# A four-layer graph network on one core: three kinds of 256x256 turns moved from TensorE to VectorE blocks and DMA

### What is the reference?

```python
def L0(x, W, a, beta, adj):                     # attention
    h = x @ W
    e = leaky_relu((h @ a[:F])[:, :, None] + (h @ a[F:])[:, None, :], 0.2) * adj
    return elu(softmax(e, axis=2) @ h + beta * h)

def L1(x, adj, Wq, Wk, Wv):                     # relation
    rel = adj.T * ((x @ Wq.T) @ (x @ Wk.T).T)
    return (rel / norm(rel, axis=2)) @ (x @ Wv.T)

def L2(x, adj, weight, bias):                   # graph convolution, degree-normed adj
    return norm_adj @ (x @ weight) + bias

def L3(h, adj, w3, u3, w4, w5, u5):             # gated recurrence, T = 3
    for _ in range(3):
        a = adj @ h;  av = concat([a, a])
        z = sigmoid(av @ w3.T + b3 + h @ u3.T + bu3)
        r = sigmoid(av @ w4.T + b4 + h @ u3.T + bu3)
        hv = tanh(av @ w5.T + b5 + (r * h) @ u5.T + bu5)
        h = (1 - z) * h + z * hv
    return h

for layer in (L0, L1, L2, L3):
    x = layernorm(x + layer(x, ...))
```

### Which lines change?

The turn of x1 and of x3 (all groups but the first) and the turn of the last h (all groups but the last) leave TensorE. VectorE transposes each 32x32 block on its own partitions (`x1_blocks`, `x3_blocks`, `h_blocks`, one instruction for a whole 256x256 matrix), and 16 DMAs on SyncE's queue (`regroup`), each 32 partitions x 4 chunks of 32 f32, carry the blocks to the partitions where they belong: x1 into `rel`, x3 into `hT`, the last h into `YO`. ScalarE no longer copies x3's turn out of PSUM. The statistics use one semaphore in place of two, keep and gain share one, the five orders of the engines are new, the loop begins at group 4 in place of 5, and 37 clock-holding products stand in place of 42. The core of the diff, without the other changed orders:

```diff
+        Q = P // 32
+        MOVES = 16 * Q * Q
+
+        def blocks_by_target(t):
+
+            return flat(t).rearrange("p (j a b n) -> p b a j n", j=Q, a=2, b=2)
+
+        def blocks(t):
+            return flat(t).rearrange("p (b a j n) -> p b a j n", j=Q, a=2, b=2)
...
+            def regroup(dst, src, landed):
+
+                for q in range(Q):
+                    for j in range(Q):
+                        to = dst[j * 32:j * 32 + 32, :, :].rearrange("p a (b q n) -> p (a b) q n", q=Q, n=32)
+                        of = flat(src)[q * 32:q * 32 + 32, j * P:j * P + P].rearrange("p (c n) -> p c n", n=32)
+                        sp.dma_start(to[:, :, q, :], of).then_inc(landed, 16)
+
+            def x1_regroup(g, b):
+                s = f[b]
+                sp.wait_ge(s["x1_blocks"], g)
+                sp.wait_ge(s["front_psum"], in_bank(g - 1, "relT"))
+                sp.wait_ge(s["rel_hi"], g)
+                sp.wait_ge(s["rel_lo"], g)
+                regroup(rel[b], SQ[b], s["x1_landed"])
+
+            def x3_regroup(g, b):
+
+                sp.wait_ge(h[b]["x3_blocks"], g)
+                sp.wait_ge(h[b]["h_blocks"], g)
+                regroup(hT[b], hv[b], h[b]["hT_landed"])
+
+            def h_regroup(g, b):
+
+                stored, copied = 16 * g, g + 1
+                once(sp, f[b]["stored"], stored)
+                sp.wait_ge(h[b]["h_blocks"], copied)
+                regroup(YO[b], keep[b], h[b]["hN_landed"])
...
-                at(4, store, 1)
-                at(2, keep_x3, 1)
+                at(2, x3_regroup, 1)
+                at(3, h_regroup, 1)
                 at(2, keep_x3, 0)
                 at(0, load_x, 1)
+                at(1, x1_regroup, 1)
                 at(3, store, 0)
+                at(2, keep_x3, 1)
+                at(1, x3_regroup, 0)
+                at(2, h_regroup, 0)
+                at(0, x1_regroup, 0)
+                at(3, store, 1)
 
             def last_turns():
 
-                store(G - 4, 1); store(G - 3, 0); keep_x3(G - 2, 1); store(G - 3, 1); keep_x3(G - 2, 0)
-                keep_x3(G - 1, 0); store(G - 2, 0); store(G - 2, 1); keep_x3(G - 1, 1); store(G - 1, 0)
...
                 s = f[b]
                 first(pe, g, c["matrix_lo"], made(("u3", "w4")[b]))
                 pe.wait_ge(s["x1_ready"], 2 * g + 2)
+                transpose_tiles(pF[b], X1[b]).then_inc(s["front_psum"], 1)
+
+            def l1_y(g, b):
+                s = f[b]
+                first(pe, g, c["matrix_lo"], made("gqk"))
                 once(pe, s["y_ready"], 2 * g)
-                transpose_tiles(pF[b], X1[b]).then_inc(s["front_psum"], 1)
-
-            def l1_y(g, b):
-                s = f[b]
-                first(pe, g, c["matrix_lo"], made("gqk"))
                 pe.wait_ge(s["part_hi"], parted(g, "xT1"))
                 pe.wait_ge(s["part_lo"], parted(g, "xT1"))
                 product(pF[b], gqk, xT[b], N).then_inc(s["front_psum"], 1)
...
             def x3_to_T(g, b):
                 first(pe, g, c["matrix_lo"], made("u5"))
                 pe.wait_ge(f[b]["x3_ready"], 2 * g + 2)
-                once(pe, h[b]["yo_ready"], g)
                 transpose_tiles(pA[b], XH[b]).then_inc(h[b]["state_psum"], 1)
 
             def aggregate(g, b, t, adj):
                 pe.wait_ge(h[b]["hN_hi"], 3 * g + t + 1)
                 pe.wait_ge(h[b]["hN_lo"], 3 * g + t + 1)
-                pe.wait_ge(h[b]["hT_taken"], g + 1)
+                first(pe, g, h[b]["hT_landed"], 1)
+                if t == 0:
+                    once(pe, h[b]["hv_ready"], 6 * g)
...
             def x1T_hi(g, b):
                 s = f[b]
-                act.wait_ge(s["front_psum"], in_bank(g, "xT1"))
-                copy(flat(xT[b][0]), pF[b][:, :]).then_inc(s["part_hi"], 1)
+                if isinstance(g, int) and g == 0:
+                    act.wait_ge(s["front_psum"], in_bank(g, "xT1"))
+                    copy(flat(xT[b][0]), pF[b][:, :]).then_inc(s["part_hi"], 1)
+                    return
+                act.wait_ge(s["x1_landed"], MOVES * g)
+                act.wait_ge(s["front_psum"], in_bank(g - 1, "out2"))
...
             def take_x3_T(g, b):
                 act.wait_ge(h[b]["state_psum"], in_state(g, 0, "x3T"))
-                copy(flat(hT[b]), pA[b][:, :]).then_inc(h[b]["hT_taken"], 1)
+                copy(flat(hT[b]), pA[b][:, :]).then_inc(h[b]["hT_landed"], 1)
 
             def take_x3_N(g, b):
                 act.wait_ge(f[b]["x3_ready"], 2 * g + 2)
-                once(act, h[b]["state_psum"], 10 * g - 2)
+                once(act, h[b]["state_psum"], 8 * g)
                 copy(flat(hN[b][0]), flat(XH[b])).then_inc(h[b]["hN_hi"], 1)
 
             def take_x3_hi(g, b):
-                act.wait_ge(h[b]["hT_taken"], g + 1)
+                if isinstance(g, int) and g == 0:
+                    act.wait_ge(h[b]["hT_landed"], 1)
+                else:
...
+            def x1_blocks(g, b):
+
+                dve.wait_ge(f[b]["x1_ready"], 2 * g + 2)
+                dve.wait_ge(f[b]["norm_ready"], 2 * g)
+                dve.transpose(blocks_by_target(SQ[b]), blocks(X1[b])).then_inc(f[b]["x1_blocks"], 1)
+
             def x1T_lo(g, b):
                 s = f[b]
                 dve.wait_ge(s["part_hi"], parted(g, "xT1"))
-                lo(flat(xT[b][1]), pF[b][:, :], flat(xT[b][0])).then_inc(s["part_lo"], 1)
+                whole = pF[b][:, :] if isinstance(g, int) and g == 0 else flat(rel[b])
...
+            def x3_blocks(g, b):
+
+                dve.wait_ge(f[b]["x3_ready"], 2 * g + 2)
+                dve.wait_ge(h[b]["h_new"], 3 * g)
+                dve.transpose(blocks_by_target(hv[b]), blocks(XH[b])).then_inc(h[b]["x3_blocks"], 1)
+
+            def h_blocks(g, b):
+
+                dve.wait_ge(h[b]["h_new"], 3 * g + 3)
+                dve.transpose(blocks_by_target(keep[b]), blocks(hT[b])).then_inc(h[b]["h_blocks"], 1)
+
...
             def kept(g, b, t):
 
                 dve.wait_ge(h[b]["z_ready"], 2 * (3 * g + t + 1))
+                if t == 0:
+                    once(dve, h[b]["hN_landed"], MOVES * g)
                 dve.scalar_tensor_tensor(flat(keep[b]), flat(tz[b]), -1.0, flat(hT[b]), ALU.add,
...
             def residual3(g, b):
+                dve.wait_ge(f[b]["xr_copied"], 16 * g + 16)
+                if not (isinstance(g, int) and g == G - 1):
+                    dve.wait_ge(h[b]["hN_landed"], MOVES * g + MOVES)
+                    dve.tensor_tensor(flat(YO[b]), flat(YO[b]), flat(XR[b]), ALU.add).then_inc(h[b]["yo_ready"], 1)
+                    return
                 dve.wait_ge(h[b]["state_psum"], in_state(g, 2, "hN"))
-                dve.wait_ge(f[b]["xr_copied"], 16 * g + 16)
                 once(dve, f[b]["stored"], 16 * g)
                 dve.tensor_tensor(flat(YO[b]), pA[b][:, :], flat(XR[b]), ALU.add).then_inc(h[b]["yo_ready"], 1)
...
-            l0_s2_rows(0, 1); hold_clock(pF[1], 6); l0_turn(0, 0); turn_matrix("u3")
-            hold_clock(pF[1], 12); l0_attend(0, 0); l0_turn(0, 1); l0_project(0, 0)
...
-            hold_clock_after_flag(14); x1_to_T(0, 0); turn_matrix("w34")
...
+            turn_matrix("wv"); hold_clock(pF[1], 12); turn_matrix("u3"); hold_clock(pF[1], 7); l0_turn(0, 0); turn_matrix("w4"); l0_attend(0, 0); l0_turn(0, 1)
+            l0_project(0, 0); turn_matrix("w34"); l0_attend(0, 1); hold_clock_after_wv(9); l0_project(0, 1); x1_to_T(0, 0); turn_flags()
```

More of the change, by code:

```diff
@@ L191, in in_state @@
         def in_state(g, t, what):
-            return 10 * g + 3 * t + dict(x3T=1, a=2, hv=3, hN=4)[what]
+            return 8 * g + 3 * t + dict(x3T=1, a=2, hv=3, hN=4)[what]
         def in_gate(g, t, what):
@@ L203, in in_bank @@
         def in_bank(g, what):
-            return len(BANK) * g + BANK.index(what) + 1
+            return (len(BANK) - 1) * g + BANK.index(what) + 1
         def parted(g, what):
@@ L415, in hold_clock, with hold_clock_after_wv @@
                               skip_group_check=True)
-            def hold_clock_after_flag(products):
-                pe.wait_ge(c["adj_flag"], 1)
+            def hold_clock_after_wv(products):
+                pe.wait_ge(c["matrix_lo"], made("wv"))
                 hold_clock(pR[1], products)
@@ L666, in merged @@
-                    at(2, candidate_a, 0, 1)
-                    at(2, candidate_rh_hi, 0, 1)
-                    at(2, candidate_rh_lo, 0, 1)
-                    at(2, x3_to_T, 1)
                     at(1, l1_relation, 0)
                     at(1, l0_turn, 1)
+                    at(2, candidate_rh_hi, 0, 1)
+                    at(1, l1_turn_rel, 0)
+                    at(2, candidate_rh_lo, 0, 1)
+                    at(1, l0_attend, 1)
+                    at(1, l1_out, 0)
+                    at(0, l0_s2_rows, 0)
@@ L689, in merged @@
+                    at(2, candidate_a, 0, 2)
                     at(1, l2_aggregate, 0, adj)
-                    at(2, gate_r, 0, 2)
+                    at(2, gate_z, 0, 2)
```

(192 more changed lines are left out.)

680 lines of the change are left out of this document (255 added, 425 removed).

### What does the profiler show before the change?

One profiled execution on the slowest core, in us unless ns is written; L12 is line 12 of the kernel. 1 busy time (PEld: TensorE's weight loads), 2 busy tenths in 40 slices (PEclk: granted clock), 3 DMA queues, 4 the chain that ended last, 5 costly groups with the idle time before them and its releaser, 6 DMA issues.

```text
span 1279.3 us, 29428 instructions
## 1 busy us (share of the span) xinstructions
PE 1242.5 (97%) x10515; PEld 1232.9 (96%) x10515; DVE 1032.0 (81%) x2469; ACT 894.1 (70%) x2027; POOL 413.8 (32%) x714
## 2 busy tenths in 40 slices
PE   4899999999999999999999999999999999999996
PEld 4799999999999999999999999999999999999996
DVE  6888888767888888888888888888888888877864
ACT  4776777667767677676776777677677777776654
POOL 1342323322342333425223342423334232333310
PEclk9999999999999999999999999999999999999998
DMA  5000010000100010000000000000010000000001
GB/s 148 18 26 18 1 34 9 26 17 18 34 17 16 16 33 16 16 23 26 16 16 19 31 16 16 16 33 16 16 33 16 16 16 33 25 0 18 34 2 34
DMA packets 27141, 30.09 MB, mean 24 GB/s; under 512 B 3280, under 2 KB 22224, under 8 KB 27088
## 3 DMA queue, kind: packets, MB, share of 16 engines
q1 hardware_dynamic: 27088, 29.37, 7.0%
HBM read 12.59 MB, written 8.39 MB: 16 GB/s over the span
## 4 chain that ended last, share of the span: by engine, by line
PE 91%; DVE 4%; ACT 3%; issue 1%; DMA 0%; POOL 0%; SPq 0%; ACTq 0%; DVEq 0%; POOLq 0%
PE gates L345 21%; PE relation L345 19%; PE aggregate L345 17%; PE gates L533 7%; PE aggregate L562 7%; PE attention L345 6%; PE aggregate L364 4%; PE aggregate L569 3%; PE gates L540 3%; PE relation L364 2%; PE attention L364 1%; PE attention L435 1%; DMA arow<-in_L_gnn_a_dram 0%; DVE E L1273 0%; DVE hv L1402 0%
## 5 line engine op out<-in xcount | busy, mean ns | idle before, releaser
L345 PE MATMUL gates<-aT_hi,w_hi 128*128 128x256 f32 x768 | 218.3, 284 | 0.3
L345 PE MATMUL gates<-aT_lo,w_hi 128*128 128x256 f32 x768 | 214.5, 279 | 0.0
L345 PE MATMUL gates<-aT_hi,w_lo 128*128 128x256 f32 x768 | 214.3, 279 | 0.0
L1641 POOL TENSOR_TENSOR ln<-mv,minus_one 128x2 f32<-128x2 f32 x128 | 43.1, 336 | 431.8 <-DVE mv L1245 431.8
L345 PEld LDWEIGHTS gates<-aT_hi,w_hi 128*128 128x128 f32 x768 | 144.4, 188 | 1.7 <-issue 1.1
L345 PEld LDWEIGHTS gates<-aT_lo,w_hi 128*128 128x128 f32 x768 | 144.4, 188 | 0.0
L345 PEld LDWEIGHTS gates<-aT_hi,w_lo 128*128 128x128 f32 x768 | 144.3, 188 | 0.0
L942 ACT ACTIVATE tr<-gates,br 128x256 f32<-128x256 f32 x192 | 81.2, 479 | 75.8 <-PE gates L345 75.7
L864 ACT ACTIVATE X<-Y,ln 128x256 f32<-128x256 f32 x128 | 69.9, 596 | 59.3 <-POOL ln L1646 59.0
L345 PE MATMUL aggregate<-aT_hi,w_hi 128*128 128x256 f32 x384 | 109.9, 286 | 0.0
L1632 POOL TENSOR_TENSOR hN_lo<-XH,hN_hi 128x512 fp32r<-128x512 f32 x32 | 45.5, 1423 | 191.5 <-ACT hN_hi L793 191.5
(11 more groups left out here) (201 smaller groups left out, 4626.1 us busy)
## 6 DMA issues: line engine op xcount, KB each, us to landing
X<-in_x_dram SPq DMA_DIRECT2D x32, 256.0 KB, 2.9
XR<-XH SPq DMA_DIRECT2D x32, 256.0 KB, 2.3
out_dram<-YO SPq DMA_DIRECT2D x32, 256.0 KB, 2.8
tz<-in_L_gnn_w_w_dram SPq DMA_DIRECT2D x1, 512.0 KB, 6.9
tr<-in_L_gnn_w_w_dram SPq DMA_DIRECT2D x1, 512.0 KB, 7.6
rh<-in_L_gnn_w_w_dram SPq DMA_DIRECT2D x1, 512.0 KB, 7.8
hv<-in_L_gnn_W_dram SPq DMA_DIRECT2D x1, 256.0 KB, 2.9
arow<-in_L_gnn_a_dram SPq DMA_DIRECT2D x2, 128.0 KB, 4.6
```

Of the source, the lines that this page charges most:

```text
L345: mm = pe.matmul(o, l, r, start=start and j == 0, stop=stop and j == len(terms) - 1, skip_group_check=True)
L1641: pool.tensor_tensor(small[:, 2, :], means[:, :, 0], minus_one[:, :], ALU.mult).then_inc(ready, 1)
```

### How fast was the old version?

| | |
|---|---|
| time, median of 3 runs | 1281.56 us (1279.83 to 1282.15) |
| profiled execution: its own time / its span | 1281.1 us / 1279.3 us |
| TensorE matmul busy | 1242.5 us, 97% |
| TensorE weight load busy | 1232.9 us, 96% |
| VectorE busy | 1032.0 us, 81% |
| ScalarE busy | 894.1 us, 70% |
| GpSimd busy | 413.8 us, 32% |
| mean granted TensorE clock | 0.997 of full speed |
| DMA | 27,141 packets, 30.09 MB |
| TensorE's share of the chain that ended last | 91% |

### Faster or slower?

New time over old: 1.074, so slower.

| | before | after |
|---|---|---|
| time, median | 1280.9 us (4 runs) | 1376.6 us (4 runs, 1374.2 to 1376.7) |
| ratio, 95% interval | | 1.074 (1.072 to 1.076) |
| span of the profiled execution | 1279.3 us | 1372.4 us |
| TensorE busy | 1242.5 us | 1255.2 us |
| VectorE busy | 1032.0 us | 1083.5 us |

The kernel became 7.4% slower. 365 matmuls fewer run on TensorE (the 360 transposes and five clock-holding products), and yet it is busy for longer and idle for 117 us instead of 37 us.

The account below looks back on a forecast made before the run. The prediction took TensorE to bound the kernel: 1281.6 us less 54.6 us for removed transposes is 1227 us, plus about 8 us given back for waits makes 1235 us, range 1223 to 1262 us.

Parts of the forecast that it names:

- TensorE bounds the kernel before the change: Whole run: TensorE is 97% busy over the span and busy all 640 us from 320 to 960 us.
- SyncE's queue fits: SyncE's queue: 16 issues of 0.485 us take 7.8 us a regrouping; six take 47 us of an 80 us turn.
- The strongest way to be slower: SyncE's queue: at 0.9 us an issue, a turn's 96 take 86 us, run near 1350 us; slower overall 0.09.
- 128 B packets fit on the DMA engines: DMA engines: 184,320 added packets at 53 ns each take 47% of the engines' time, which fits.
- ScalarE loses work off the path: ScalarE: loses 30 copies of 0.6 us, off the path.
- 360 transposes give back 54.6 us of TensorE: TensorE: 90 turns of four matmuls each leave, at about 0.15 us per matmul, giving 54.6 us.
- 8 us given back for waits and a fuller VectorE: Whole run: about 8 us of the gain is lost to waits on late regroupings and the fuller VectorE.
- VectorE does a block transpose in about 0.69 us: VectorE: 90 added block transposes, 0.686 us for an operation on 128x512 f32, estimated at 62 us.

### Why was the prediction wrong?

The forecast was 1235 us, 46 us faster; the kernel took 1376.6 us. It failed at the check that SyncE's queue is no limit, and in two smaller steps.

**TensorE bounds the kernel before the change: right.** It was busy in all of the 640 us from 320 to 960 us and held 91% of the chain of waits that ended last.

**SyncE's queue fits, since the six regroupings of a turn of the loop take 47 of 80 us: wrong, and the main cause of the result.** A regrouping is the 16 DMAs that put the blocks of one matrix in place; issuing them takes 10.3 us of a queue that works in order. With only twelve of the sixteen issued (a quarter of the data not moved, x1 read from the block-transposed tile), and all compute instructions, waits and orders as in the changed kernel, it took 1273.0 us; with all sixteen 1376.6 us. So 104 us hang on the last four issues of each regrouping. Two things were wrong in that step.

- The cost of an issue was mis-sized. It was taken from another DMA of the kernel before, 0.485 us for a whole tile between two SBUF tiles; a block DMA of 32 partitions x 4 chunks of 128 B takes 0.60 us, and 0.04 us pass before the next. That makes 61.6 us in a turn, not 47 (and a turn took 76.4 us before the change, not 80). Twelve issues of 0.643 us take the time that was forecast for sixteen, 7.7 us, and that kernel took 1273.0 us: with the forecast cost of an issue, the 104 us would most likely not have been lost.
- The test itself was of the wrong kind. It compared the queue's busy time in a turn with the turn. After the change the queue is held for about 65 of 80.8 us, so this comparison passes even with the measured cost, and the queue is still what sets the turn, because the work around it is a loop: x1 lands, is split, TensorE makes a product of it, VectorE comes to the next block transposes, and the queue issues x3, h and x1 again. The 31 us of issues of half a turn and 8.5 to 9.8 us of dependent steps follow each other. As an estimate, a turn is six regroupings and 19.2 us (80.8 - 61.6) of the rest of the loop: 66 us with the forecast 7.8 us a regrouping, which is under the 75.5 us of a turn with twelve DMAs, and 80.8 us with the real 10.3 us, which is not. With x1 turned by TensorE again, the queue was held for only about 44 of 78.9 us, and the kernel still took 1338.1 us: VectorE could write a tile again only when h's last DMA had landed, 22 us after its block transposes, and its fixed order held up all that stood behind.

**The strongest way to be slower, an issue of 0.9 us that ends near 1350 us: the right place, the wrong numbers.** The loss came at 0.64 us, gap included, and by the estimate above it begins at (75.5 - 19.2) / 96 = 0.59 us. The 1350 us had no working behind them: a turn of 80.8 us instead of 75.5 already made 1376.6 us of 1273.0, so one of 86 us would have ended well above that.

**128 B packets fit on the DMA engines: right, with a price far too high.** Their time rose from 7.0% to 17.9% of 16 engines, where 47% had been estimated for the added packets alone. With three quarters of the packets left out and all issues kept, the kernel still took 1343.6 us; the 33 us that it gained go with the shorter regroupings, 10.0 us instead of 10.3.

**ScalarE loses work off the path: right.** Its busy time fell by 7 us, not by the 18 of 30 copies of 0.6 us, and it holds 4% of the chain that ended last.

**360 transposes give back 54.6 us of TensorE: too much.** The forecast took 0.15 us for each from the busy time of the transposes by themselves. One lasts 0.27 us and overlaps the next; four that start 0.11 us apart are busy for 3 x 0.11 + 0.27 = 0.60 us, 0.15 us each, but the next matmul starts before the last of them has ended. In the chain of waits of the kernel before, where each step is what the next had to wait for, four of them take 0.44 us and twelve products 1.40 us:

```profile
619.10 1.40 PE gates L345 x12
...
623.42 0.44 PE aggregate L364 x4
```

90 x 0.44 us are 39.6 us, so by this estimate the best time to be had was 1281.6 - 39.6 = 1242 us, not 1227.

**8 us given back for waits and a fuller VectorE: too little.** The kernels with one, eight or twelve DMAs of sixteen, whose queue was free, took 1272 to 1273 us, about 31 us above 1242. With VectorE's block transposes cut to a sixteenth of their columns, the one with one DMA took 1259.1 us, so 14 us of the 31 are VectorE's added work: it was not the bottleneck by its busy time (89% from 320 to 960 us with twelve DMAs), but TensorE was idle for 8 of the 640 us, where before it was for none, and for 2 with the small transposes. The other 17 us stay open: the new orders of five streams are in it, and they were not tried with the old work.

**VectorE does a block transpose in about 0.69 us: right.** The three kinds took 0.710, 0.694 and 0.689 us. The Trainium skill ("VectorE: DVE Perf Modes", section "The three transpose paths") says that VectorE transposes 32x32 blocks only and not a full 128x128. This case shows what that leaves to do: 0.7 us of VectorE, and then 10.3 us of issues and 1.8 us of landing to put the blocks in place, for 0.44 us of TensorE.

In sum: 1235 us forecast, 15 us for the transposes' smaller worth (estimated), 23 us for underestimated waits (31 - 8) and 104 us for the queue make 1377 us. Only the 104 us and the 14 us of VectorE's work are measured by taking one thing away; the split of the rest is worked out.

### What carries over to other kernels?

Price a DMA by what its issue holds the queue, for its own shape, and count the issues: cutting one tile move into 16 costs 16 issues, whatever the bytes. Do not ask whether a queue's busy time fits into the turn; follow one value from the engine that makes it through the queue (with every DMA ahead of it) to its landing and on to the next value that the queue waits for, and compare that loop with the turn. And size what leaves a pipelined TensorE by its pieces in the chain of waits, not by the busy time of a group of short instructions. Two ways out were not tried, so no run shows their worth: issuing some of the DMAs from another engine's queue, and another order of the regroupings.

### What was not expected of the hardware?

- The issue of a DMA on SyncE's queue hardly depends on its packets: 0.601 us for 128 packets of 128 B, 0.591 us for 32, and the landing has a median of 1.8 us for either. The queue's packet counts rose by 144 and 48 for each of the 1,440 DMAs of these kernels, so each DMA has 16 packets beside those of its data.
- With the same 10,150 matmuls TensorE was busy for 1255.2 us in the kernel after and for 1217.0 us in the one with eight DMAs of sixteen, so idling went with more than the idle time. Part of it is the granted clock, 0.983 of full speed (2.4 GHz, the higher of its two levels) in the mean against 0.998. The idle time alone does not tell it: from 80 to 320 us the kernel after idled for 8% at 0.98, and the one with x1 turned by TensorE again for 6% at 1.00.
- A VectorE operation of 0.69 us at times takes 1.7 to 1.8 us. In the kernel with one DMA `rh` is one, and a large operation of GpSimd on SBUF runs beside it; from the timelines of VectorE and GpSimd:

```profile
656.73 1.78 DVE L1415 SCALAR_TENSOR_TENSOR rh<-tr,hT 128x512 f32<-128x512 f32 x1
...
656.68 1.28 POOL L1662 TENSOR_TENSOR hN_lo<-XH,hN_hi 128x512 fp32r<-128x512 f32 x1 [3.75 <-ACT hN_hi L812]
```

  VectorE's operation ended 0.55 us after GpSimd's. The Trainium skill ("SBUF — State Buffer", section "Terms") calls the SBUF ports that the two share an exclusive lock, held for a whole instruction, which blocks the other; this row agrees with it. It happens before the change as well (the mean of `hT` was 822 ns there, and 690 after it). VectorE's busy time rose by 51.5 us for 62.8 us of block transposes, so less time rather than more went into it after the change, and it does not explain the loss.
